# Two layers of cross-attention: row scores on row tiles of TensorE, four banks for them, and the output projection in halves

### What is the reference?

```python
# layer 0 (weights quantised to -1, 0, 1 times a factor)
xn = layer_norm(x, gamma, beta)
q, k, v = xn @ bit_quant(Wq).T + bq, ctx @ bit_quant(Wk).T + bk, ctx @ bit_quant(Wv).T + bv
scores = jnp.einsum('bqhd,bkhd->bhqk', q, k) * SCALE      # 16 heads of 16
probs = jax.nn.softmax(scores, axis=-1)
x = x + (jnp.einsum('bhqk,bkhd->bqhd', probs, v).reshape(B, T, C) @ bit_quant(Wo).T + bo)
# layer 1
normed = x * rsqrt(mean(x * x) + EPS) * norm_w
q, k, v = split_heads(normed @ wq), split_heads(ctx @ wk), split_heads(ctx @ wv)   # 16 heads of 64
attn = jax.nn.softmax(jnp.einsum('bhqd,bhkd->bhqk', q, k), axis=-1)
out = x + merge_heads(attn @ v) @ wo
```

### What does the change do?

- Layer 0's row scores use only the f16 parts. Four heads are computed by four matmuls of 32 rows each, at row positions 0, 32, 64 and 96 of TensorE, each into a bank of its own (`mps` and `sps`). Two new tiles, `QR` and `KR`, are filled for this by 12 more DMAs for each batch item.
- Layer 1's row scores of heads 0 to 7 and 12 to 15 use only the f16 parts too, by matmuls of 64 rows at positions 0 and 64, in groups of four or two; heads 8 to 11 are as before.
- A group waits until the maxima of the group before it are taken.
- `mps` also takes the turns mT1, xT0, q0, K0.0, K0.1 and xT1; `ops` takes V0.2, oT1 and the transposed maxima of layer 0; `proj` keeps the others.
- Layer 1's output projection is issued in two halves, and several projections, ScalarE's and VectorE's steps are moved to fit.

```diff
+LAYER1 = ("V1.3", "V1.4", "mT1", "V1.5", "oT0", "O1")
+AHEAD = ("xT0", "q0", "K0.0", "K0.1", "V0.0", "V0.1")
+PROJ_TURNS = (
+    ["V1.3", "V1.4", "V1.5"]
+    + ["K1.0", "O0", "V0.0", "K1.1", "oT0"]
+    + ["V0.1", "K1.2", "q1.0", "q1.1", "K1.3", "V1.0", "K1.4", "V1.1", "K1.5", "K1.6", "O1", "K1.7", "V1.2"]
 )
-FIRST_TURNS = [t for t in BODY_TURNS if t not in LAYER1]
-NEAR_LAST_TURNS = [t for t in BODY_TURNS if t not in AHEAD]
-assert [t for t in BODY_TURNS if t in AHEAD] == list(AHEAD)
-assert [t for t in BODY_TURNS if t in LAYER1] == list(LAYER1)
-LATER = len(AHEAD) + len(FIRST_TURNS)
+ROW_TURNS = ["mT1", "xT0", "q0", "K0.0", "K0.1", "xT1"]
...
+        def row_bank(i):
+
+            return mps[0:T, i, 0:S] if i < 2 else sps[0:T, i - 2, 0:S]
...
+            def gather_rows0(n):
+
+                sp.wait_ge(qh0_ready, n + 1)
+                for q in range(4):
+                    for head in range(2):
+                        at = 32 * q + 16 * head
+                        sp.dma_start(QR[at:at + 16, head, :, :], qh0[64 * head + q:64 * head + 64:4, :, :]
+                                     ).then_inc(qr_in, 16)
+                sp.wait_ge(k0_hi, n * 2 + 2)
+                for q in range(4):
+                    sp.dma_start(KR[32 * q:32 * q + 32, :, :], kh0[q:P:4, :, :]).then_inc(kr_in, 16)
...
-            def row_scores(layer, h, b):
-
-                if h >= 2:
-                    pe.wait_ge(max_done[layer], b * H + h - 1)
-                if layer == 1:
-                    pe.wait_ge(k_lo[1], b * H + h + 1)
-                    q, k = qA[:, h, :], KA[:, h, :]
-                else:
-                    q, k = q0[0:96, h % 2, h // 2, :], K0[0:96, h // 2, :]
-                pe.matmul(mps[0:T, h % 2, 0:S], q, k, start=True, stop=True).then_inc(max_full[layer], 1)
+            def rows0(i, b):
+
+                if b is not None:
+                    t, head = divmod(i, 2)
+                    if i == 0:
+                        pe.wait_ge(qr_in, b * 128 + 128)
+                        pe.wait_ge(kr_in, b * 64 + 64)
+                    else:
+                        pe.wait_ge(max_done[0], b * H + 4 * i)
+                    for q in range(4):
+                        r = slice(32 * q, 32 * q + 32)
+                        pe.matmul(row_bank(q), QR[r, head, t, :], KR[r, t, :], start=True, stop=True,
+                                  tile_position=(32 * q, 0)).then_inc(max_full[0], 1)
+
+            def rows1(heads, b):
+
+                pe.wait_ge(qh1_ready, b * 2 + 1 + heads[0] // 8)
+                taken(pe, f"K1.{heads[-1] // 2}", b)
+                if heads[0] > 0:
+                    pe.wait_ge(max_done[1], b * H + heads[0])
+                elif b < LAST:
+                    pe.wait_ge(max_done[0], (b + 1) * H + H)
+                for h in heads:
+                    r = slice(64 * (h % 2), 64 * (h % 2) + 64)
+                    pe.matmul(row_bank(h % 4 if h < QUADS else h % 2), qh1[r, h // 8, h % 8 // 2, :], KA[r, h, :],
+                              start=True, stop=True, tile_position=(64 * (h % 2), 0)).then_inc(max_full[1], 1)
+
+            def row1(h, b):
+
+                pe.wait_ge(qA1_in, b * 64 + 64)
+                pe.wait_ge(k_lo[1], b * H + h + 1)
+                pe.wait_ge(max_done[1], b * H + (h - 3 if h < QUADS + 2 else h - 1))
+                pe.matmul(row_bank(h % 2), qA[:, h, :], KA[:, h, :], start=True, stop=True).then_inc(max_full[1], 1)
 
...
-                pe.transpose(sps[0:H, 0, 0:T], mx[0][0:T, :], ident[0:T, 0:T]).then_inc(max0_turned, 1)
+                    taken(pe, "oT1", b - 2)
+                pe.transpose(ops[0:H, 0, 0:T], mx[0][0:T, :], ident[0:T, 0:T]).then_inc(max0_turned, 1)
...
-                        row_scores(1, h, b)
-
-            def rows0(heads, m):
-                if m is not None:
-                    for h in heads:
-                        row_scores(0, h, m)
+            def project_out1(half, b):
+
+                i, before = turn("O1", b, LAST)
+                if half == 0:
+                    pe.wait_ge(proj_read[i], before)
+                pe.wait_ge(ol1_ready, b * 2 + half + 1)
+                for k in range(4 * half, 4 * half + 4):
+                    w = slice(C * k, C * k + C)
+                    for n, (oo, ww) in enumerate(((oh1, wh1), (oh1, wl1), (ol1, wh1))):
+                        mm = pe.matmul(proj[0:T, i, 0:C], oo[:, k, :], ww[:, 3, w],
+                                       start=k == 0 and n == 0, stop=k == 7 and n == 2)
+                if half == 1:
+                    mm.then_inc(proj_full[i], 1)
+
+            def late_rows1(first, b):
+                if b is not None:
+                    rows1(range(first, first + 2), b)
 
             def body(b, n, m, parity):
...
                         value_tile1(u, b, 1 - parity, (k,))
 
-                rows1(range(EARLY, EARLY + 1), b)
+                v1(3, 0)
+                late_rows1(12, b)
                 s0(2)
-                rows1(range(EARLY + 1, EARLY + 2), b)
+                v1(3, 1)
                 s0(3)
-                v1(3, 0)
+                v1(4, 0)
                 s0(4)
-                rows1(range(EARLY + 2, EARLY + 3), b)
-                v1(3, 1)
+                late_rows1(14, b)
+                w0(0)
                 s0(5)
-                rows1(range(EARLY + 3, H), b)
-                w0(0)
                 s0(6)
+                v1(4, 1)
                 if b is not None:
                     transpose_max1(b)
-                v1(4, 0)
                 s0(7)
-                v1(4, 1)
-                s0(8)
                 if m is not None:
                     transpose_x(0, m)
+                s0(8)
+                v1(5, 0)
                 s0(9)
                 w0(4)
                 s0(10)
...
+                    value_tile0(0, m, 1 - parity)
                 w1(4)
                 s1(10)
                 if n is not None:
...
-                    transpose_x(1, n)
-                if m is not None:
-                    value_tile0(0, m, 1 - parity)
                 if n is None:
                     transpose_out(1, b)
-                    project_out(1, b)
+                    project_out1(0, b)
+                    project_out1(1, b)
                 else:
-                    if m is not None:
-                        pe.wait_ge(q0_in, m * 96 + 96)
-                        pe.wait_ge(k0_in, m * 48 + 48)
-                    rows0(range(0, 2), m)
+                    taken(pe, "xT1", n)
+                    rows0(0, m)
                     if m is not None:
                         value_tile0(1, m, 1 - parity)
                     key_tile1(2, n, parity)
-                    rows0(range(2, 4), m)
                     queries1(0, n)
-                    rows0(range(4, 6), m)
+                    rows0(1, m)
                     if m is not None:
                         value_tile0(2, m, 1 - parity)
                     if b is not None:
                         transpose_out(1, b)
                     queries1(1, n)
-                    rows0(range(6, 8), m)
                     key_tile1(3, n, parity)
-                    rows0(range(8, 10), m)
+                    rows0(2, m)
                     if b is None:
                         pe.wait_ge(w1_lo, 3)
                     value_tile1(0, n, parity)
-                    rows0(range(10, 12), m)
                     key_tile1(4, n, parity)
-                    rows0(range(12, 14), m)
+                    rows0(3, m)
+                    value_tile1(1, n, parity)
                     key_tile1(5, n, parity)
-                    rows0(range(14, H), m)
-                    value_tile1(1, n, parity)
+                    rows1(range(0, 4), n)
+                    key_tile1(6, n, parity)
                     if m is not None:
                         transpose_max0(m)
-                    pe.wait_ge(qA1_in, n * 64 + 64)
-                    rows1(range(0, 2), n)
-                    key_tile1(6, n, parity)
-                    rows1(range(2, 4), n)
+                    if b is not None:
+                        project_out1(0, b)
+                    rows1(range(4, 8), n)
+                    if b is not None:
+                        project_out1(1, b)
+                    row1(8, n)
+                    row1(9, n)
                     key_tile1(7, n, parity)
-                    rows1(range(4, 6), n)
-                    if b is not None:
-                        project_out(1, b, range(6, 10), n)
-                    else:
-                        rows1(range(6, 10), n)
+                    row1(10, n)
+                    value_tile1(2, n, parity, (0,))
+                    row1(11, n)
+                    value_tile1(2, n, parity, (1,))
                     if m is not None:
+                        pe.wait_ge(q0_in, m * 96 + 96)
+                        pe.wait_ge(k0_in, m * 48 + 48)
                         pe.wait_ge(mrow_in[0], m * 16 + 16)
```

(190 more changed lines are left out.)

14 lines of the change are left out of this document (6 added, 8 removed).

### Where does the old version spend its time?

How to read it: one execution, slowest core, us unless ns; L and a number is a source line. 1 busy time by engine, 2 the same in 40 slices (tenths; PEclk the granted TensorE clock), 3 DMA queues, 4 the chain that set the end, 5 groups by cost and what they waited for, 6 DMA issues and landing times.

```text
span 1630.7 us, 50696 instructions
## 1 busy us (share of the span) xinstructions
PE 1564.1 (96%) x20674; PEld 1184.5 (73%) x20674; DVE 1048.5 (64%) x2621; ACT 1130.9 (69%) x2501; POOL 907.6 (56%) x1007
## 2 busy tenths in 40 slices
PE   2699999999999999999999999999999999999998
PEld 1377777777777777777777777777777777777776
DVE  4666666666666666666666666666666666666653
ACT  2477667777667777667777667777767777767764
POOL 6356565556565556565556565556565555565553
PEclk8699999999999999999999999999999999999999
DMA  4322332232332232332232332332332332332211
GB/s 123 83 51 51 64 57 50 54 59 47 64 58 49 54 63 43 63 63 45 55 65 43 61 63 44 59 62 42 61 63 44 62 58 47 57 63 49 49 24 37
DMA packets 153990, 91.68 MB, mean 56 GB/s; under 512 B 90417, under 2 KB 152993, under 8 KB 153761
## 3 DMA queue, kind: packets, MB, share of 16 engines
q1 hardware_dynamic: 153760, 88.46, 27.7%
HBM read 21.32 MB, written 3.67 MB: 15 GB/s over the span
## 4 chain that ended last, share of the span: by engine, by line
PE 76%; DMA 10%; SPq 3%; ACT 3%; DVE 3%; issue 3%; POOL 2%; POOLq 0%; ACTq 0%; DVEq 0%
PE proj L467 15%; PE proj L453 13%; PE mps L491 11%; DMA K<-kh 9%; PE proj L573 5%; PE proj L479 5%; PE ops L537 5%; PE ops L544 5%; PE sps L515 5%; PE sps L520 4%; PE sps L521 3%; SPq L307 2%; PE proj L418 2%; POOL kl L1229 2%; PE proj L410 1%
## 5 line engine op out<-in xcount | busy, mean ns | idle before, releaser
L1229 POOL TENSOR_TENSOR KA<-k,KA 64x375 f16<-64x375 f32 x512 | 459.8, 898 | 338.1 <-ACT k L781 310.5
L1032 DVE TENSOR_REDUCE mx<-mps 112x1 f32<-112x375 f32 x1024 | 516.1, 543 | 202.6 <-PE mps L491 202.3
L838 ACT ACTIVATE prob<-sps 128x448 f32<-128x448 f32 (+1 forms) x768 | 400.0, 541 | 137.9 <-PE sps L515 83.4
L780 ACT ACTIVATE KA<-proj 64x375 f16<-64x375 f32 x512 | 244.1, 477 | 88.7 <-PE proj L453 85.7
L544 PE MATMUL ops<-V,prob 128*64 128x65 f32 (+3 forms) x6144 | 199.8, 222 | 0.0
L520 PE MATMUL sps<-qA,KA 128*128 128x112 f16 (+1 forms) x1536 | 197.8, 216 | 1.3 <-ACT prob L838 0.7
L521 PE MATMUL sps<-qB,KB 128*128 128x112 f16 (+1 forms) x1536 | 196.1, 215 | 0.0
L544 PEld LDWEIGHTS ops<-V,prob 128*64 128x64 f32 (+3 forms) x6144 | 186.5, 130 | 9.4
L520 PEld LDWEIGHTS sps<-qA,KA 128*128 128x128 f16 (+1 forms) x1536 | 159.8, 110 | 25.2 <-ACT prob L838 7.2
L521 PEld LDWEIGHTS sps<-qB,KB 128*128 128x128 f16 (+1 forms) x1536 | 159.8, 110 | 10.0
L453 PE MATMUL proj<-ctxh,wh 128*128 128x375 f16 x512 | 166.5, 325 | 0.3 <-ACT k L781 0.3
(11 more groups left out here) (119 smaller groups left out, 3182.7 us busy)
## 6 DMA issues: line engine op xcount, KB each, us to landing
KB<-KA SPq DMA_DIRECT2D x64, 375.0 KB, 5.5
qA<-qh SPq DMA_DIRECT2D x128, 112.0 KB, 2.5
ctx<-in_ctxT SPq DMA_DIRECT2D x32, 375.0 KB, 5.4
K<-kh SPq DMA_DIRECT2D x64, 187.5 KB, 4.6
K<-kl SPq DMA_DIRECT2D x32, 187.5 KB, 4.5
x<-in_x SPq DMA_DIRECT2D x32, 112.0 KB, 2.1
q<-qh SPq DMA_DIRECT2D x128, 28.0 KB, 1.9
out<-xout SPq DMA_DIRECT2D x32, 112.0 KB, 3.1
```

The costliest lines, as they stand in the source:

```text
L780: nc.scalar.activation(KA[r, 2 * t + half, :], bank[r, 0:S], ACT.Copy)
L838: nc.scalar.activation(prob[0:rows, u % NPROB, :], sps[0:rows, u % 2, 0:G], ACT.Exp, scale=SCALE1 if layer else SCALE0).then_inc(exp_done[ ...
L1032: nc.vector.tensor_reduce(mx[layer][0:T, at:at + 1], mps[0:T, h % 2, 0:S], AX.X, ALU.max).then_inc(max_done[layer], 1)
L1229: nc.gpsimd.tensor_tensor(out, a, hi, ALU.subtract).then_inc(done, 1)
```

### What were the times without the change?

| what | value |
| --- | --- |
| median of 3 runs (lowest to highest) | 1633.63 us (1632.91 to 1634.18) |
| profiled execution: its time, its span | 1632.77 us, 1630.7 us |
| TensorE (PE) busy; its weight loads (PEld) | 1564.1 us (96%); 1184.5 us (73%) |
| VectorE (DVE), ScalarE (ACT), GpSimd (POOL) busy | 64%, 69%, 56% |
| 807.0 to 831.5 us: PE, DVE, ACT, POOL busy of 24.5 us | 24.41, 16.89, 18.12, 17.60 us |
| 831.5 to 856.0 us: the same | 24.36, 14.15, 19.54, 9.98 us |
| granted TensorE clock, both stretches | 1.00 |
| chain that ended last | PE 76%, DMA 10% (`K<-kh` 9%) |

### What was predicted before the run?

TensorE was taken to bound the body. 32 turns times (2.45 - 0.3) us is 69 us, plus 10 us for the keys' DMA, 79 us less than 1633.6 us: about 1555 us, range 1535 to 1592 us.

### Faster or slower?

Change in run time: -2.9%.

The changed kernel takes 1586.12 us (median of 4 runs, 1583.19 to 1588.77), the kernel before 1633.28 us beside it. The ratio is 0.971 (95% interval 0.9692 to 0.9728): 47 us less, where 79 us less were forecast. The profiled execution took 1588.77 us, its span is 1587.0 us.

The account below looks back on a forecast made before the run.

Parts of the forecast that it names:

- TensorE bounds the body: In the body, TensorE is busy 24.41 and 24.36 of 24.5 us, so time off its queue shortens the 48.71 us turn.
- Row tiles run side by side: In the row scores, the main assumption: matmuls on row tiles overlap, at best removing 12 + 6 steps, 2.9 us a turn.
- A group of four costs 0.20 to 0.30 us: On TensorE's queue, a row-score group takes this instead of one matmul's 0.16 us, leaving 2.2 to 2.7 us saved a turn.
- up to 6 of 18 saved steps: In layer 1's row scores, twelve heads become six steps, part of the 12 + 6 steps removed at best, 2.9 us.
- The wait for the keys' DMA gives 10 us: Layer 0's row scores stop waiting for the key remainder; 10 us of 20.4 us counted, as 12 more DMAs share the queue.
- Waits of 0.3 us a turn for maxima come back: Between row-score groups, maxima need about 2.3 us against 2.2 to 3 us of TensorE work, so small waits return.
- The forecast's way to a slower kernel: In row-score groups, serial matmuls and 0.5 us waits eight times a turn: about 1750 us; chance of slower 0.05.

### Why the forecast had the right direction and too large a gain

**TensorE bounds the body, so what leaves its queue shortens the turn.** Right: it is busy 96% of the span before and after. The turn went from 48.69 to 47.29 us, the kernel from 1633.28 to 1586.12 us (ratio 0.971, 0.9692 to 0.9728). The forecast was 1555 us: the direction was right, the gain 47 us instead of 79.

**Row tiles run side by side.** Right, and the main cause of the gain: four matmuls of 32 rows start within 0.01 us of each other. With layer 0's row scores computed over the whole array (each then sums over four heads) and nothing else changed, the kernel took 1612.75 us, so these tiles are worth 27 of the 47 us.

**A group of four costs 0.20 to 0.30 us, a pair a little more than one matmul, and 2.2 to 2.7 us a turn remain.** This is the term that was mis-sized: 1.35 us remain, of which about 1.0 us are the groups' own (an estimate from the times below) and the rest longer steps behind some row scores in the kernel before. The forecast gave as its reason that four weight loads must follow one another; the four start within 0.01 us. What it charged nothing for is the change of tiling. The last full matmul ahead of a group has a step 0.09 us longer, and the next full one starts 0.30 us after the group's start, where a full matmul of 375 columns has a step of 0.16 us. The sum is 0.39 to 0.40 us for two tiles of 32 rows, for four of them, and for two of 64. Against four full matmuls (0.64 us) that gains 0.24 us; against a pair (0.32 us) it loses 0.07 us. With the same 16 matmuls of layer 0 issued as eight pairs instead of four groups of four, the kernel took 1633.32 us, 47 us more.

Packing layer 1, counted with up to 6 of 18 saved steps, was worth nothing in time. With its packed row scores put over the whole array on the same operands (each then mixes two heads), the kernel took 1584.75 us: TensorE's queue got 0.14 us a turn longer, and the waits and the rest made up for it. What the packing does is free these row scores from the DMA that doubles the queries. Over the whole array on the doubled queries they waited for it, and the kernel took 1707.31 us.

The price could have been read in the kernel before, where a row score at 830.97 us has a step of 0.25 instead of 0.16 us where matmuls on column tiles follow it at 831.22. The Trainium skill, TensorEngine Tiling (Array Packing), Key Properties, says "Changing tiling mode (not just tile) drains the TensorE". The trace agrees in that neither the weights nor the matmuls of a group start before those 0.09 us have passed; whether the array is empty by then it can't show, as the ends of matmuls are modelled.

**The wait for the keys' DMA gives 10 us.** Right in its mechanism, too small in its size. Before, TensorE stood 0.53 us a turn ahead of layer 0's first row score, over 31 turns 16 us, and after the change this wait is gone; the forecast took the page's idle time of 20.4 us and halved it for the 12 new DMAs. These don't touch the row scores, as their two small tiles are issued ahead of the full ones, but they hold SyncE for about 0.6 us each. With the first row score waiting for the full keys again, the kernel took 1870.34 us, 284 us more: in a turn TensorE stood 6.8 us longer, and it then worked 4.6 us at the lower clock of 1.2 GHz, which costs about 2.3 us more. That the 16 us were the wait's is read from the two traces; no run took away the wait alone.

**Waits of 0.3 us a turn for maxima come back.** The sum was nearly met, its parts weren't. Two maxima take 1.00 us in the trace before (at 823.07 us) and not the 0.93 us of the forecast, which changes little. For maxima of row scores the wait is 0.15 us a turn, at one place. Another 0.28 us stand ahead of the transpose of the next item's rows, which VectorE scales after the last maxima. With these scaled earlier, the kernel took 1586.62 us: the wait went over to the transpose of the maxima, 0.34 us.

Together: 1.35 + 0.53 us less, 0.43 us of waits and 0.05 us spread more, is 1.40 us a turn, 43 us over 31 turns; the profiled spans differ by 43.7 us. (The profiled execution after the change is the slowest of four; the medians differ by 47.2 us.) The forecast's way to a slower kernel, tiles that run one after another, with each group of maxima making TensorE wait 0.5 us, didn't come about in either half. What the moved banks and the halved output projection are worth by themselves wasn't tried.

### What carries over to other kernels?

Price a packed group by its change of tiling, here 0.09 us ahead of it and 0.30 us to the next full matmul, and not by its tiles: put four in a group, and leave pairs alone unless they need less data or fewer DMAs. Look for this price in the trace before the change: the step of a full matmul just ahead of tiled ones may show it, as it did here. Before an operand is built by more DMAs, count their issues on the queue (here 0.6 us each) and issue the ones that the bounding engine needs first. When a wait of that engine is taken away by reordering a second engine's work, look for what moved back instead. Where a change can make the bounding engine stand for microseconds in every turn, count more than the wait: here 2.45 us more of standing made a turn 3.87 us longer, as the clock fell.

### What did the runs show of the hardware that was not expected?

- Two and four row tiles cost the same: a pair of 32 rows holds the queue for 0.30 us after it starts, four of 32 rows for 0.30 us, a pair of 64 rows for 0.30 us. The weight loads of the four start within 0.01 us.
- A change to column tiles costs the full matmul ahead of it the same 0.09 us (0.25 instead of 0.16 us, in the kernel before).
- A DMA of 7 KB and one of 187.5 KB both hold SyncE's queue for about 0.6 us; with twelve more of them ahead, TensorE stood 7.1 us a turn for the full keys (1870.34 us).
- After TensorE had stood for 2.2 us the granted clock went to 1.2 GHz for 3.4 us, while it worked, once in nearly every turn (1707.31 us); where TensorE stood for 6.7 us, the clock fell while it stood and was at 1.2 GHz for 10.2 us, 6.0 us of them at work (1870.34 us).
- The page's list of idle time misses short pauses, as matmuls overlap: the 0.09 us ahead of a group show only in the starts of the timeline.
